# Reordering the opening of a fused cross-attention and expert kernel

**Profiler page.** How to read it: one execution, slowest core, us unless ns; L and a number is a source line. 1 busy time by engine, 2 the same in 40 slices (tenths; PEclk the granted TensorE clock), 3 DMA queues, 4 the chain that set the end, 5 groups by cost and what they waited for, 6 DMA issues and landing times.

```text
span 82.4 us, 1644 instructions; the slowest of 8 cores (80.9 to 82.4 us)
## 1 busy us (share of the span) xinstructions
PE 76.7 (93%) x617; PEld 62.0 (75%) x617; DVE 42.5 (52%) x118; ACT 48.5 (59%) x117; POOL 30.2 (37%) x36
## 2 busy tenths in 40 slices
PE   3999999999999899999987999999999999999960
PEld 3997775767978678878845697688898788877950
DVE  2002996699698976046955442242429054741720
ACT  6025438486999867859998768941996122801000
POOL 3700000002303940006808996399389930000000
PEclk9999999999999999999999999999999999999999
DMA  0968999703994023000000087741200000000011
GB/s 0 287 116 278 308 297 291 292 14 88 275 404 193 4 56 127 0 0 0 0 8 0 4 251 179 215 171 17 110 0 0 0 0 0 0 8 0 15 48 64
DMA packets 3321, 8.48 MB, mean 103 GB/s; under 512 B 369, under 2 KB 882, under 8 KB 3314
## 3 DMA queue, kind: packets, MB, share of 16 engines
q1 hardware_dynamic: 3314, 8.38, 32.7%
HBM read 8.12 MB, written 0.26 MB: 102 GB/s over the span
## 4 chain that ended last, share of the span: by engine, by line
PE 74%; ACT 9%; DMA 8%; DVE 3%; SPq 2%; issue 1%; DVEq 0%
PE ps L930 62%; DMA w_l<-in_w_gate_m 8%; PE ps L1171 5%; ACT gu_hi L294 3%; PE ps L1072 3%; ACT ckblk L294 2%; DVE top L707 2%; PE ps L1261 2%; ACT ctx_hi L294 1%; DVE kblk L702 1%; ACT sm L422 1%; DVE y L590 1%; ACT t_hi L294 1%; SPq L265 1%; ACT res L294 0%
## 5 line engine op out<-in xcount | busy, mean ns | idle before, releaser
L850 POOL TENSOR_TENSOR gu_lo<-stage,gu_hi 128x1024 fp32r<-128x1024 f32 (+1 forms) x6 | 12.8, 2146 | 8.1 <-ACT gu_hi L294 8.1
L930 PE MATMUL ps<-idle 128*128 128x256 f32 x33 | 9.5, 403 | 1.4 <-DVE idle L593 1.4
L930 PE MATMUL ps<-gu_hi,t_hi 128*128 128x512 f32 (+1 forms) x24 | 9.4, 391 | 0.1
L930 PE MATMUL ps<-gu_lo,t_hi 128*128 128x512 f32 (+1 forms) x24 | 8.9, 371 | 0.0
L854 POOL TENSOR_TENSOR rms<-mean_sq,minus_half 128x1 f32<-128x1 f32 x6 | 3.4, 559 | 14.3 <-ACT sm L309 9.9
L930 PEld LDWEIGHTS ps<-idle 128*128 128x128 f32 x33 | 6.8, 263 | 2.3 <-DVE idle L593 1.4
L707 DVE TENSOR_REDUCE top<-ps 128x8 fp32r<-128x512 f32 x8 | 5.2, 687 | 3.2 <-PE ps L930 3.2
L850 POOL TENSOR_TENSOR down_lo<-stage,down_hi 128x1024 fp32r<-128x1024 f32 (+1 forms) x3 | 6.0, 2030 | 1.5 <-ACT down_hi L294 1.5
L930 PE MATMUL ps<-gu_hi,t_lo 128*128 128x512 f32 (+1 forms) x24 | 6.0, 371 | 0.0
L930 PE MATMUL ps<-down_hi,h_hi 128*128 128x256 f32 (+1 forms) x18 | 5.8, 329 | 0.0
L930 PE MATMUL ps<-qkv_hi,t_hi 128*128 128x512 f32 (+1 forms) x16 | 5.7, 357 | 0.0
(11 more groups left out here) (177 smaller groups left out, 184.1 us busy)
## 6 DMA issues: line engine op xcount, KB each, us to landing
stage<-in_w_gu SPq DMA_DIRECT2D x4, 512.0 KB, 6.0
stage<-in_w_qkv SPq DMA_DIRECT2D x4, 384.0 KB, 8.7
stage<-in_w_down SPq DMA_DIRECT2D x2, 512.0 KB, 4.0
stage<-in_w_gu SPq DMA_DIRECT2D x2, 352.0 KB, 3.4
stage<-in_w_dense SPq DMA_DIRECT2D x1, 512.0 KB, 10.0
xw<-in_xw SPq DMA_DIRECT2D x1, 384.0 KB, 3.5
w_late<-in_w_late SPq DMA_DIRECT2D x1, 384.0 KB, 6.0
gxf<-in_gxf SPq DMA_DIRECT2D x1, 314.0 KB, 6.3
```

Of the source, the lines that this page charges most:

```text
L850: pool.tensor_tensor(lo, stage[0:rows, n % RING, 0:cols], f32(hi), ALU.subtract).then_inc(w_lo_r[n % RING], 1)
L930: return pe.matmul(o, lhs, rhs, start=start, stop=stop, skip_group_check=True)
```

**Starting point.**

| | before |
|---|---|
| time, median of 3 runs | 84.32 us (84.1 to 84.73) |
| span of the profiled execution, slowest core | 82.4 us |
| TensorE products busy | 76.7 us (93%) |
| VectorE, ScalarE, GpSimd busy | 42.5, 48.5, 30.2 us |
| granted TensorE clock, mean of core 0 | 0.998 |
| first product that isn't idle starts | 4.80 us |
| first qkv product starts | 17.36 us |

**Reference program.**

```python
# layer 0, per sequence of 64 tokens: x (64, 256), c (64, 128)
mem    = c @ W_mem.T                                     # (64, 256)
attn   = softmax(x @ mem.T / sqrt(256))
mctx   = attn @ mem
gate   = sigmoid(concat(x, mctx) @ W_gate.T + b_gate)
x      = rmsnorm(x + gate * mctx) * norm_w
# layer 1: two experts, vm picks one for each token
vm     = (type == 1) & (next type == 1)
n      = rmsnorm(x) * ln_in_w
q,k,v  = where(vm, n @ v_qkv, n @ l_qkv)                  # 256 -> 768
q,k    = rotary(q), rotary(k)
x     += where(vm, ctx @ v_dense, ctx @ l_dense)          # ctx: causal attention
x     += cross_attention(rmsnorm(x) * w, c) @ cdense_w
x     += where(vm, mlp_v(m), mlp_l(m))                    # m = rmsnorm(x) * w, inner 688
```

**Change tried.** Loads: `w_gate_m` and `gxf` come third and fourth, and `b_gate` fifth. TensorE: the first idle products read a constant of the program (14 of them, no wait) in place of the `idle` tile; 19 idle products stand in the opening where 27 did; q0, the transposes, the scores and the two `x_tok` come first, the four `gate_x` later. ScalarE: q0 is copied out first, the high parts of chunks 1 and 2 are gone from its list, and the squares of the normalised rows come earlier. VectorE: it takes the high parts of chunks 1 and 2 and keeps the low part of chunk 3 alone; `weigh(0)` stands ahead of the high parts of chunks 2 and 3; the softmax is one run, with the expert picks behind it; the first rotary stands ahead of `split_ft(1)`. GpSimd: positions and the low parts of chunks 0, 1 and 2, ahead of the square roots, and `root(0, 0)` behind `root_both(0)`.

```diff
@@ -263,9 +263,9 @@
 
             sp.dma_start(xw[:, :], a["xw"]).then_inc(xw_in, 16)
             sp.dma_start(c_t[:, :], a["c_t"]).then_inc(c_in, 16)
+            sp.dma_start(w_gate_m, a["w_gate_m"]).then_inc(gate_m_in, 16)
+            sp.dma_start(gxf[:, :], a["gxf"]).then_inc(gxf_in, 16)
             sp.dma_start(b_row[:, :], a["b_gate"]).then_inc(b_in, 16)
-            sp.dma_start(gxf[:, :], a["gxf"]).then_inc(gxf_in, 16)
-            sp.dma_start(w_gate_m, a["w_gate_m"]).then_inc(gate_m_in, 16)
             load_chunk(0)
             load_chunk(1)
             load_chunk(2)
@@ -474,32 +474,30 @@
                 copy(hi, turned).then_inc(h_hi_r, 1)
 
             act.preload_act_table(ACT.Exp)
+            q0_out()
             wmt_out()
-            bias_high()
-            q0_out()
             c_tok_out(0)
             exp0()
             c_tok_out(1)
             gm_out()
             p0_t_out()
+            bias_high()
             am_out(0)
-            split_chunk(1)
             am_out(1)
             gate(0)
-            split_chunk(2)
             fused_v(0)
             split_ft(0)
             gate(1)
             squares_f(0)
+            squares_g(0)
             trig_out()
             mask_tables()
             fused_v(1)
-            squares_g(0)
+            trig_scale(0)
             split_ft(1)
             squares_f(1)
-            trig_scale(0)
+            squares_g(1)
             fill_vblk(0)
-            squares_g(1)
             split_chunk(7)
             trig_scale(1)
             split_chunk(4)
@@ -605,7 +603,7 @@
                     last = dve.memset(cvblk[64 * e:64 * e + 64, :, :, :, 2 * CHD + e:2 * CHD + e + 1], 1.0)
                 last.then_inc(filled, 1)
 
-            def softmax0_and_picks():
+            def softmax0():
 
                 sc0 = ps[:, SC0, 0:P].rearrange("p (t s) -> p t s", s=S)
                 p = p0[:, 0, :].rearrange("p (t s) -> p t s", s=S)
@@ -615,40 +613,28 @@
                 dve.tensor_tensor(p, sc0, top0[:, :].unsqueeze(2).to_broadcast([P, NT, S]),
                                   ALU.subtract).then_inc(low0_r, 1)
 
+                dve.wait_ge(exp0_r, 1)
+                dve.tensor_reduce(sum0[:, 0, :], p, AX_X, ALU.add).then_inc(sum0_r, 1)
+                dve.wait_ge(sum0_r, 1)
+                dve.reciprocal(sum0[:, 1, :], sum0[:, 0, :]).then_inc(inv0_r, 1)
+                dve.wait_ge(inv0_r, 1)
+                dve.tensor_tensor(p, p, sum0[:, 1, :].unsqueeze(2).to_broadcast([P, NT, S]), ALU.mult).then_inc(p0_r, 1)
+
+            def expert_picks():
+
                 dve.wait_ge(gxf_in, 16)
                 dve.tensor_scalar(mask_is1[:, :, :], mask_in, 1.0, None, ALU.is_equal).then_inc(is1, 1)
                 dve.wait_ge(is1, 1)
                 dve.scalar_tensor_tensor(out=pick[:, 0, :], in0=mask_is1[:, 0, :], scalar=consts[:, 6:7],
                                          in1=mask_is1[:, 1, :], op0=ALU.mult, op1=ALU.mult).then_inc(pick_v, 1)
-
-                dve.wait_ge(exp0_r, 1)
-                dve.tensor_reduce(sum0[:, 0, :], p, AX_X, ALU.add).then_inc(sum0_r, 1)
                 dve.wait_ge(pick_v, 1)
                 dve.tensor_scalar(pick[:, 1, :], pick[:, 0, :], -1.0, 1.0, ALU.mult, ALU.add).then_inc(picks, 1)
-                dve.wait_ge(sum0_r, 1)
-                dve.reciprocal(sum0[:, 1, :], sum0[:, 0, :]).then_inc(inv0_r, 1)
                 dve.wait_ge(picks, 1)
                 dve.tensor_scalar(pick_half[:, :, :], pick[:, :, :], 0.5, None, ALU.mult).then_inc(half_r, 1)
-                dve.wait_ge(inv0_r, 1)
-                dve.tensor_tensor(p, p, sum0[:, 1, :].unsqueeze(2).to_broadcast([P, NT, S]), ALU.mult).then_inc(p0_r, 1)
 
             def bias_low():
                 dve.wait_ge(b_hi_r, 1)
                 lo_part(b_lo[:, :], b_row[:, :], b_hi[:, :]).then_inc(b_lo_r, 1)
-
-            def positions():
-
-                dve.wait_ge(gxf_in, 16)
-                dve.tensor_copy(pos_f[:, :], pos_i).then_inc(pos_done, 1)
-                dve.wait_ge(pos_done, 1)
-                dve.tensor_scalar(pos_neg[:, :], pos_f[:, :], 0.0, float(S), ALU.is_lt, ALU.mult).then_inc(pos_done, 1)
-                dve.wait_ge(pos_done, 2)
-                dve.tensor_tensor(pos_f[:, :], pos_f[:, :], pos_neg[:, :], ALU.add).then_inc(pos_done, 1)
-                dve.wait_ge(pos_done, 3)
-                dve.tensor_scalar(pos_f[:, :], pos_f[:, :], 0.0, float(S - 1), ALU.max, ALU.min).then_inc(pos_done, 1)
-                dve.wait_ge(pos_done, 4)
-                dve.tensor_scalar(onehot[:, :, :], pos_f[:, :].unsqueeze(1).to_broadcast([S, 2, S]),
-                                  consts[0:S, 7:8], None, ALU.is_equal).then_inc(pos_done, 1)
 
             def fuse(t):
 
@@ -778,27 +764,26 @@
                     dve.wait_ge(down_mm, t + 2)
                 weighted_sum(y[:, t, :], second, out_factor[:, 1, t:t + 1], res[:, t, 0:D]).then_inc(y_r, 1)
 
+            idle_zeros()
             fixed_columns()
-            idle_zeros()
+            softmax0()
+            expert_picks()
             bias_low()
-            softmax0_and_picks()
-            positions()
             split_hi(0)
-            split_lo(0)
-            split_lo(1)
+            split_hi(1)
             fuse(0)
             fused_l(0)
+            weigh(0)
+            split_hi(2)
             split_hi(3)
-            split_lo(2)
             split_lo(3)
             split_ft(0)
             fuse(1)
             fused_l(1)
-            weigh(0)
             weigh(1)
             ones_in_blocks()
+            rotary(0, 1)
             split_ft(1)
-            rotary(0, 1)
             rotary(0, 0)
             k_out(0)
             rotary(1, 1)
@@ -891,6 +876,20 @@
                 pool.wait_ge(gxf_in, 16)
                 pool.tensor_tensor(qkv_scale[:, :], ln[:, 0, :], ln[:, 2, :], ALU.mult).then_inc(scale_r, 1)
 
+            def positions():
+
+                pool.wait_ge(gxf_in, 16)
+                pool.tensor_copy(pos_f[:, :], pos_i).then_inc(pos_done, 1)
+                pool.wait_ge(pos_done, 1)
+                pool.tensor_scalar(pos_neg[:, :], pos_f[:, :], 0.0, float(S), ALU.is_lt, ALU.mult).then_inc(pos_done, 1)
+                pool.wait_ge(pos_done, 2)
+                pool.tensor_tensor(pos_f[:, :], pos_f[:, :], pos_neg[:, :], ALU.add).then_inc(pos_done, 1)
+                pool.wait_ge(pos_done, 3)
+                pool.tensor_scalar(pos_f[:, :], pos_f[:, :], 0.0, float(S - 1), ALU.max, ALU.min).then_inc(pos_done, 1)
+                pool.wait_ge(pos_done, 4)
+                pool.tensor_scalar(onehot[:, :, :], pos_f[:, :].unsqueeze(1).to_broadcast([S, 2, S]),
+                                  consts[0:S, 7:8], None, ALU.is_equal).then_inc(pos_done, 1)
+
             def cross_q_weights():
                 pool.wait_ge(late_in, 16)
                 for k in range(KD):
@@ -902,8 +901,12 @@
             causal_mask()
             zero_blocks()
             qkv_scales()
+            positions()
+            split_lo(0)
+            split_lo(1)
+            split_lo(2)
+            root_both(0)
             root(0, 0)
-            root_both(0)
             root_both(1)
             split_lo(4)
             root(0, 1)
@@ -936,8 +939,10 @@
                 return mm(o, ll, rh, False, stop)
 
             def first_warm(n):
-                pe.wait_ge(idle_set, 1)
-                keep_warm(n, H(0))
+
+                zeros = nc.const_aps.tensor(0.0, [P, 2 * P], F32).bitcast(F32R)
+                for _ in range(n):
+                    mm(ps[:, H(0), 0:2 * P], zeros[:, 0:P], zeros)
 
             def keep_warm(n, bank):
 
@@ -1294,41 +1299,31 @@
                     left_unit(G(t), slice(D, E * D), True, False)
                     units(G(t), slice(D, E * D), range(FULL), None, FULL - 1).then_inc(down_mm, 1)
 
-            first_warm(12)
+            first_warm(14)
+            q0_product()
+            wmt()
+            ctx_tok()
+            scores0()
+            x_tok(0)
+            x_tok(1)
             warm_start()
             warm_start()
-            warm_start()
-            warm_start()
-            wmt()
-            q0_product()
-            warm_start()
-            warm_start()
-            ctx_tok()
-            scores0()
-            warm_start()
-            x_tok(0)
-            gate_x(0, 0)
-            warm_start()
             gm_product()
-            gate_x(1, 0)
             probs0_t()
-            gate_x(0, 1)
             warm_start()
             attend0()
+            gate_x(0, 0)
+            gate_x(0, 1)
             gate_bias(0)
             context_gate(0)
-            warm_gate()
-            warm_gate()
+            gate_x(1, 0)
             gate_x(1, 1)
             trig_product()
-            x_tok(1)
-            warm_gate()
             gate_bias(1)
-            warm_gate()
-            warm_gate()
+            context_gate(1)
             warm_gate()
             fused_t(0)
-            context_gate(1)
```

(1 more changed line is left out.)

**Predicted.** TensorE, issuing almost without a gap, was taken as the bound; the 1.1 us won before the first qkv product was mostly lost again, 0.3 to 0.6 us stayed: 84.3 - 0.4 = 83.9 us, range 82.7 to 84.9 us.

**Outcome.** The edit cost 3.3% of the run time.

| | before | changed |
|---|---|---|
| time, median of 4 runs | 84.53 us (84.1 to 84.77) | 87.18 us (86.88 to 87.49) |
| ratio, 95% interval | | 1.0334 (1.0297 to 1.0371) |
| profiled execution: span of the slowest core | 82.4 us | 85.4 us |

The change costs 2.65 us. Ratios are over undisturbed runs, those in which neither half of the chip ran at a visibly lower clock and which lie within 1.5% of the kernel's fastest; where the second limit leaves out runs that the argument needs, their times are given too.

What follows compares the result with a forecast made beforehand.

Steps and rivals of the forecast that it cites:

- GpSimd's low parts: Low part of chunk 2, moved to GpSimd: about 1.7 us for 768 columns, second-half weights ready near 18.6 us, before 18.2.
- the strongest way to a slower kernel: GpSimd's low parts collide with VectorE's work and delay the rotary's square roots by 1 us more: 85.0 us; no own chance.
- The wait for norm0: On VectorE, chunk 2's high part stands behind the first weighing by norm0, issued at 6.39 us, landing at 15.9 us.
- The qkv stage ends within 0.2 us of where it did: TensorE stalls for the second-half weights, so the first qkv stage ends within 0.2 us of its old end.
- What was to stay, 0.3 to 0.6 us of the second tile: Second tile's early context gate and a rotary before the second low split: 0.3 to 0.6 us on VectorE's chain to the scores.
- The opening: First scores 0.7 us earlier, first context product 0.7 to 1.1 us earlier, first high qkv product about 16.25 us, not 17.36.

**Why the prediction was wrong.**

I had forecast 83.9 us; the kernel takes 87.18 us, 2.65 us more than before. The main cause is the move of three low-part subtractions from VectorE to GpSimd. With these alone put back, the changed kernel runs at 1.0126 times the time of before in place of 1.0334.

- **The failed step: GpSimd's low parts were counted as work beside VectorE's.** The sum gave GpSimd 1.7 us for the low part of chunk 2 (2.37 us for 1024 columns makes 1.78 for 768) and had no term for what VectorE's own work loses beside it; its subtraction of chunk 3 had taken 0.96 us. GpSimd needed 1.79 to 2.09 us, close to that, but VectorE's instructions that read and write SBUF alone stood still meanwhile: that subtraction took 2.46 us, the copy of chunk 1's high part over 2.2 us on four of the eight cores in place of 0.55, the masked copy of the fused row 0.64 to 2.23 us in place of 0.35. I had named a collision of the two engines as the strongest way to a slower kernel, but put its price on GpSimd's square roots behind the low parts, 1 us, 85.0 us in all. The collision was right and its path wrong: what came late was VectorE's own chain, and the chain that ended last on the slowest core doesn't pass through a square root there. It also stood in front of the first transposes of the fused row, where I hadn't looked: the first qkv product came at 17.48 us on average, and at 16.53 us with the low parts and the rest of that work back in their places.
- **The wait for norm0, the weights of the first normalisation: right in mechanism.** I expected it to land at 15.9 us and to hold the high parts of chunks 2 and 3 behind the weighing that reads it. It landed at 15.95 us on average and at 17.29 on the slowest core, and the weighing started at 16.31 and 17.39; on four of the eight cores it was VectorE's work ahead of the weighing, not norm0, that came last. Without the wait the changed kernel took 86.19 and 86.55 us, 1.026 times the time of before, some 0.6 us less.
- **"The qkv stage ends within 0.2 us of where it did": wrong.** This followed from the two points together: the last weights were to be ready at 18.6 us and were ready at 20.17 us on average, at 21.25 on the slowest core, and it was VectorE's subtraction of chunk 3 that ended last, not GpSimd's of chunk 2; the split of the fused row started 2.5 us later than before on average.
- **What was to stay, 0.3 to 0.6 us of the second tile: wrong.** Its context gate is early, but the step that uses it, `fuse(1)`, stands on VectorE behind the chunk 3 subtraction and the first split, so the tile's transposes came 2.56 us later than before.
- **The opening: right up to the attention product, wrong after it.** I expected the scores 0.7 us and the first product behind the softmax, the attention product, 0.7 to 1.1 us earlier; on average they came 0.47 us (6.59 against 7.05) and 1.08 us earlier (9.84 against 10.92). Then the two gate products (1.13 us), which had stood in waits ahead of the attention, stood behind it, and the first context gate came at 11.93 us against 12.03. I had taken 1.1 us from there to the qkv stage. With only TensorE's order, the loads, ScalarE's first steps and the softmax changed, the first qkv product was 0.24 us earlier than before (16.53 against 16.77).
- **Not seen at all: what the earlier end of the idle block does.** The first 14 idle products end at 4.1 us, where 16 had ended at 5.1, and until its first load lands TensorE stands still for up to 0.94 us. With TensorE's order alone changed the kernel was no faster than before (ratio 1.0039 from the five fastest of ten runs; the median of all ten is 1.1% over the kernel before); with 18 idle products in it, the ratio was 0.9943. On some cores the first products run at about half rate (q0 2.08 us in place of 1.13 on three of the eight cores of the changed kernel); that the standstill causes this isn't shown, as three cores of the kernel before took 1.71 to 1.91 us with no standstill. How much of the 2.65 us the idle block is wasn't measured.
- **Not seen either: the clock behind a stall.** On one core of the changed kernel TensorE stood still for 1.58 us waiting for the low parts, and its granted clock was then 0.50 for 3.4 us. The two runs with such a core took 0.6 us more than the two without (87.45 and 87.49 against 86.88 and 86.90 us). With the three low parts moved alone, in the kernel before, the one run without such a core took 85.19 us, 0.7 us over it, and three runs with one to five of them 87.04 to 87.28 us. No experiment separates this part.

In points, per cent of the time before: 3.3 in all; 2.1 go with the low parts, 0.7 with the wait when each is undone alone, 2.7 with both; the 0.6 left have an interval from 0.05 to 1.2 and were 0.4 (0 to 0.8) with the other moves undone too, or 1.1 over all ten runs of that kernel. The idle block is worth 1.0 there (1.0039 less 0.9943), or 1.7 over all runs.

**What to carry to other kernels.**

Before work goes from VectorE to GpSimd "to run beside it", list what VectorE does in that stretch: here its copies and subtractions with all operands in SBUF waited while GpSimd's subtraction ran, so the two lists nearly added up, and the moved part was twice as long (1.80 us for 0.96). Count a stall of TensorE at more than its length: after one of 0.99 us a core worked for 3.4 us at a granted clock of 0.50, while seven others with the same stall kept 1.00. Don't put an instruction that waits for a late load ahead of work that the critical engine needs. When the first load decides when real products start, let the idle products reach to the latest core's landing, and read all cores: the slowest core sets the time, and the mean of the opening had hidden it.

**What the runs showed of the hardware.**

VectorE stood nearly still while GpSimd's subtraction ran; GpSimd's took 2.07 us in place of 1.80 when VectorE's stood beside it. On core 2 of the changed kernel the copy begun at 11.10 us ended at 13.37, 0.42 us after GpSimd's subtraction (11.15 to 12.95); on core 5 the subtraction begun at 18.79 us ended at 21.25, 0.82 us after GpSimd's (18.36 to 20.43). Instructions with one operand in PSUM kept their 0.41 to 0.42 us in the same stretch. The Trainium skill, page "GPSIMD Engine Reference", section "1. Specifications", says that GpSimd's SBUF interfaces are shared with VectorE, with contention for VectorE instructions in a 2-port mode or with two SBUF inputs. The traces agree for the subtractions, which have two inputs in SBUF (2.46 us in place of 0.96), and for the instructions with one input in PSUM, which lose nothing. The copy and the masked copy have one input in SBUF and were held as well; whether they ran in a 2-port mode no run here shows. In all of them the loss is nearly the time for which GpSimd's instruction runs beside them.

TensorE's rate in the opening can be told from durations, not from the granted clock, which reads 1.00 there. The changed kernel's core 5, stretch from 4.7 us (columns: us, busy times with counts of PE, PEld, DVE, ACT, POOL, PEclk, DMA share, GB/s):

```profile
4.70:9.00 4.30, 4.27 (x21) 3.35 (x21) 0.58 (x2) 1.33 (x5) 0.60 (x3) 1.00 0.97 264
```

In it q0 took 2.08 us, against 1.13 us on other cores, and a pair of 128-column transposes 0.63 us against 0.38. The Trainium skill, page "TensorE: Matmul & The Clock Gate", part 1 ("The HAM clock gate"), names two levels, 1.2 GHz when the array has been idle and 2.4 GHz when it has been busy; the near factor of two in these durations agrees. TensorE had run idle products from 0.76 to 4.1 us and then stood still for 0.64 us on this core. It isn't decided by the standstill alone: with TensorE's order alone changed, core 3 had waited 0.76 us, and its q0 took 1.13 us; with 18 idle products, core 2 hadn't waited, and its q0 took 1.91 us.

Later in the kernel the granted clock does show the lower level. In the changed kernel's core 2 it is 1.00 up to 20.8 us and 0.50, the level of 1.2 GHz, from there to 24.2 us, behind the standstill from 17.94 to 19.53 us; four 512-column products took 1.89 us in that stretch and 1.10 us on core 5. With the low parts moved alone, core 0 stood still from 16.50 to 17.49 us and was at 0.50 from 17.8 to 21.2 us. A standstill doesn't decide this by itself either: the seven other cores of that trace stood still for 0.98 to 1.00 us at the same point and kept 1.00.
